# Third graph layer: mask and row maximum in one VectorE instruction per graph instead of two per group of four

## The edit

The mask multiply over the whole group and the maximum over the whole group are replaced by four instructions, one for each graph. Each multiplies the graph's 128 columns by the mask, writes the product back to `e2`, and delivers the row maximum to one column of `mx2`. The wait between mask and maximum goes, and a wait on the loads of the start is added. Leaky ReLU, shift, exponent and sum are as they were.

```diff
+    LEAST = -3e38
...
                 dve.scalar_tensor_tensor(e2[:], e2[:], ALPHA, e2[:], ALU.mult, ALU.max).then_inc(S("lr_ready"), 1)
+                dve.wait_ge(w_in, 16 * len(loads))
                 dve.wait_ge(S("lr_ready"), g + 1)
-                dve.tensor_tensor(e2[:], e2[:], bc(adj_n[:], GB), ALU.mult).then_inc(S("masked2"), 1)
-                dve.wait_ge(S("masked2"), g + 1)
-                dve.tensor_reduce(mx2[:], e2[:], AX_X, ALU.max).then_inc(S("max2_ready"), 1)
+                for b in range(GB):
+                    i = dve.tensor_tensor_reduce(e2[:, b, :], e2[:, b, :], adj_n[:], 1.0, LEAST, ALU.mult, ALU.max,
+                                                 mx2[:, b:b + 1])
+                i.then_inc(S("max2_ready"), 1)
```

## The program it belongs to

```python
# third layer; its input is relu(layernorm(x)), mask is adj (0 or 1)
h  = jnp.einsum('bnc,cf->bnf', x, W)
s1 = jnp.einsum('bnf,f->bn', h, a1)
s2 = jnp.einsum('bnf,f->bn', h, a2)
e  = jax.nn.leaky_relu(s1[:, :, None] + s2[:, None, :], negative_slope=0.2)
e  = e * mask[None, :, :]
att = jax.nn.softmax(e, axis=2)
h_prime = jnp.einsum('bij,bjf->bif', att, h)
return jax.nn.elu(h_prime + beta * h)
```

## The kernel as it stood

| what | value |
|---|---|
| time, median of 3 | 817.18 us |
| the profiled execution: its own time, and the span of its trace | 818.7 us, 816.9 us |
| busy over the span: PE, PEld, DVE | 719.8, 641.3, 671.3 us |
| busy over the span: ACT, POOL | 529.0, 505.1 us |
| granted TensorE clock, mean | 0.977 of full speed |
| third layer, roughly | 570 to 750 us of the span |

### Its profile

The page is one execution under the profiler, slowest core; times in us unless marked ns, Lnnn a source line. Parts: engine busy times, 40 slices in busy tenths (PEclk is TensorE's granted clock), DMA queues, the critical chain, the costliest instruction groups (busy, mean ns, idle before and its releaser), DMA issues.

```text
span 816.9 us, 18855 instructions
## 1 busy us (share of the span) xinstructions
PE 719.8 (88%) x6545; PEld 641.3 (79%) x6545; DVE 671.3 (82%) x1309; ACT 529.0 (65%) x870; POOL 505.1 (62%) x480
## 2 busy tenths in 40 slices
PE   5999999999689999999999999998788788767997
PEld 4888888888478888888888888887766677656997
DVE  4667667666768999999999999999399999968884
ACT  2745554554267777777777777787477778754662
POOL 1632323232278888889988888888255555546983
PEclk9999999999779999999999999999899999999999
DMA  7440000000000000000000000000000000001333
GB/s 223 154 148 32 0 0 0 0 0 0 2 1 2 1 0 0 0 0 0 0 0 0 0 0 0 0 0 0 1 1 0 0 0 0 0 1 53 123 108 128
DMA packets 20915, 19.97 MB, mean 24 GB/s; under 512 B 1696, under 2 KB 20768, under 8 KB 20896
## 3 DMA queue, kind: packets, MB, share of 16 engines
q1 hardware_dynamic: 20896, 19.73, 7.3%
HBM read 11.34 MB, written 8.39 MB: 24 GB/s over the span
## 4 chain that ended last, share of the span: by engine, by line
PE 47%; issue 22%; DVE 16%; ACT 6%; POOL 6%; DMA 2%; SPq 1%; DVEq 0%; POOLq 0%; ACTq 0%
PE ps L241 14%; PE ps L333 12%; PE ps L373 6%; PE ps L362 5%; DVE h_lo L691 4%; PE ps L465 3%; PE ps L523 3%; POOL rstd L1105 2%; DVE xs L791 2%; PE ps L386 2%; DVE st L567 2%; ACT h_t L880 2%; ACT h_hi L884 2%; PE ps L256 2%; DMA xs<-in_x_dram 2%
## 5 line engine op out<-in xcount | busy, mean ns | idle before, releaser
L1149 POOL TENSOR_TENSOR pr<-wstage,mx 128x1024 f32<-128x1024 f32 x64 | 120.9, 1900 | 42.6 <-DVE mx L686 42.6
L1156 POOL TENSOR_TENSOR pr<-pr,rinv 128x1024 f32<-128x1024 f32 x64 | 120.1, 1899 | 7.2 <-DVE rinv L702 7.2
L874 ACT ACTIVATE xn<-xs,nmr,rstd 128x256 f32 (+1 forms) x192 | 99.2, 590 | 7.0 <-POOL nmr L1108 7.0
L678 DVE TENSOR_TENSOR wstage<-ps,maskb 128x1024 f32<-128x1024 f32 x64 | 76.2, 1212 | 23.2 <-PE ps L362 23.2
L567 DVE BATCH_NORM_STATS2 st<-xs 128x6 f32 (+1 forms) x256 | 89.4, 411 | 4.8 <-DMA xs<-in_x_dram 4.1
L1100 POOL TENSOR_TENSOR veps<-mv,eps_c 128x4 f32<-128x4 f32 x64 | 25.6, 400 | 105.8 <-DVE mv L574 105.8
L927 ACT ACTIVATE pr<-pr 128x1024 f32<-128x1024 f32 x64 | 67.7, 1060 | 20.6 <-POOL pr L1149 20.5
L922 ACT ACTIVATE pr_t<-ps 128x512 f32<-128x512 f32 x128 | 69.5, 597 | 16.4 <-PE ps L373 16.4
L686 DVE TENSOR_REDUCE mx<-wstage 128x8 f32<-128x1024 f32 x64 | 76.2, 1211 | 0.6
L695 DVE TENSOR_REDUCE sums<-pr 128x8 f32<-128x1024 f32 x64 | 75.1, 1194 | 0.0
L373 PE MATMUL ps<-ident,pr 128*128 128x128 f32 x512 | 69.9, 280 | 3.5 <-POOL pr L1156 1.9
(11 more groups left out here) (154 smaller groups left out, 2048.0 us busy)
## 6 DMA issues: line engine op xcount, KB each, us to landing
xs<-in_x_dram SPq DMA_DIRECT2D x16, 512.0 KB, 3.4
out_dram<-xs SPq DMA_DIRECT2D x15, 512.0 KB, 3.0
out_dram<-xs SPq DMA_DIRECT2D x2, 256.0 KB, 2.2
wq<-in_L_gnn_Wq_dram SPq DMA_DIRECT2D x1, 256.0 KB, 3.6
wk<-in_L_gnn_Wk_dram SPq DMA_DIRECT2D x1, 256.0 KB, 3.9
wv<-in_L_gnn_Wv_dram SPq DMA_DIRECT2D x1, 256.0 KB, 3.9
w_o<-in_L_gnn_Wo_dram SPq DMA_DIRECT2D x1, 256.0 KB, 5.5
wstage<-in_L_gnn_Wq_dram SPq DMA_DIRECT2D x1, 256.0 KB, 5.7
```

The costliest lines, as they stand in the source:

```text
L678: dve.tensor_tensor(sc[:, b2], ps[:, 0:R, b2 * C * N:(b2 + 1) * C * N].rearrange("p r (f n) -> p r f n", f=C), maskb[:].unsqueeze(1).unsqu ...
L874: i = act.activation(xn[:, b, :], xg(g, b, 1), ACT.Identity, bias=nmr[:, 0, b:b + 1], scale=rstd[:, 0, b:b + 1])
L1149: pool.tensor_tensor(pr[:, half, b2].rearrange("p r f n -> p (r f) n"), sc[:, b2].rearrange("p r f n -> p (r f) n"), bcol(mx[:, b2, :], N) ...
L1156: pool.tensor_tensor(t, t, bcol(rinv[:, 2 * half + b2, :], N), ALU.mult).then_inc(S("prob_ready"), 1)
```

## Timing with the edit

Change in run time: -0.78%.

The changed kernel takes 811.51 us (median of 4 runs, 810.67 to 812.79) where the kernel before took 817.48 us in the same session (817.05 to 818.64): a ratio of 0.9922, 95% interval [0.9907, 0.9936], or 6.0 us less. The profiled execution took 811.56 us, its span is 809.7 us. The granted clock is the same in both profiles, 0.977.

A forecast was written before the change was run, and what follows sets the result against it. The prediction took VectorE to bound the third layer; replacing 1.33 us of mask and maximum by 1.13 us saves 0.20 a group, 3.2 us over 16 groups, giving 814 us, range 808 to 823.

The forecast's parts named there:

- The step that said the third layer runs at VectorE's pace: Third layer: VectorE busy 48.76 of 50 us, about 9 us a group; a shorter mask and maximum shortens the period, 16 times.
- The step that priced a 128-column instruction by its pitch: VectorE's four new instructions: pitch about 0.19 us, full duration 0.27; four cost 0.77 us, saving 0.56 a group before deliveries.
- the delivery of the maximum: Row maximum from each new instruction: priced like batch-norm aggregates, 0.09 us each, making the four cost 1.13 us a group.
- The term left unsized, the added wait: Added wait on the long finished loads, with the removed semaphore: said to weigh nothing that could be sized.
- The strongest way to slower: No overlap on VectorE: 0.27 us plus 0.154 delivery per graph, 1.70 a group, 823 us in all; slower given 0.37.
- the forecast's 0.20 us a round: Predicted saving in each third-layer group, with the four instructions at 1.13 us against 1.33 now; 3.2 us in all.

## Looking back

### Why the time fell, and fell further than forecast

The forecast was 814 us, with 808 to 823 as its range; the time fell from 817.48 to 811.51 us, faster as forecast and inside the range. The main cause: one pass of VectorE over the 512 columns, with the wait ahead of it, is gone from each of 16 rounds. From the leaky ReLU to `h_lo` VectorE now needs 1.69 us where it needed 2.05, and the rest of the round is unchanged: 6.95 and 6.77 us in turn before, 6.93 and 6.77 after. So the round fell by 0.36 us (8.91 to 8.55).

- The step that said the third layer runs at VectorE's pace, and that the loops of TensorE and ScalarE pass through the same two steps, so that shortening them shortens the round, was right, and both halves were needed. In every second round VectorE waits up to 0.2 us for scores that come over TensorE and ScalarE from `h_lo`, in the other rounds for nothing but its own queue; the shortened step lies in both paths. A filler that holds VectorE's queue for 0.33 us, put in behind the row maximum and `h_lo`, brought the time to 816.66 us and the round to 8.79 us. Coming earlier with the maximum and `h_lo` is therefore not enough by itself. A saving that leaves them late was not tried.
- The step that priced a 128-column instruction by its pitch, the distance from its start to the start of the next, was right in kind and a little low: it said 0.19 us apart and 0.27 us long. The fused ones without delivery hold the queue 0.82 / 4 = 0.205 us each, and with delivery they are 0.288 us long. Cutting alone, four plain multiplies in place of one, cost 0.20 us a round and made the kernel 0.28% slower.
- The term that was mis-sized is the delivery of the maximum. The forecast gave each a share of 0.09 us in the queue, as for the batch-norm aggregates, 0.37 us a round. It does come as an instruction of its own, 82 ns long, but it starts together with the next instruction and costs 0.01 us, 0.04 a round; without the deliveries the kernel took 810.82 us.
- The term left unsized, the added wait, is not nothing: the fused step's first instruction starts 0.11 us later behind the leaky ReLU than the multiply did. With the wait alone put into the kernel before, 0.075 us of it showed in the trace; no change of the time showed (ratio 0.9991 [0.9982, 1.0001]).
- The strongest way to slower, in which each instruction's full length and a delivery of 0.154 us count, would have made the step 1.70 us; it is 0.86.

Put right one by one, the forecast's 0.20 us a round gains 0.33 by the delivery, and loses 0.05 by the pitch (0.82 in place of 0.77 for four) and 0.11 by the later start: 0.37, against 0.36 measured. The direction did not hang on these errors, but they partly cancel: with the delivery alone put right it would have been 0.53 us a round.

The sum in VectorE's queue, by starts: 1.33 us for multiply and maximum; 0.20 more for cutting in four; 0.67 less for fusing, which is the second pass with its wait (1.53 to 0.86); 0.11 to 0.12 more for the later start. That leaves 0.35 us less.

The Trainium skill, VectorE: DVE Perf Modes, section "Two Vector instructions with no wait between them", counts an instruction that writes out its accumulator as two; the trace agrees, 64 of each kind. The same page, section "Rules for kernel authors", advises for chained operations not to fuse and to keep the number of instructions low; here VectorE ran 96 instructions more and the kernel was 0.78% faster, so the measurement decides against it for this case.

### What to carry to other kernels

Price short VectorE instructions by the distance between their starts, not by their durations: here 128 columns were 0.288 us long and held the queue 0.21 us, and a small read behind them was all but free. Fusing pays by the passes over the data that it removes, here 0.67 us for 512 columns with the wait between the passes, and cutting the work to make it fit the fused form costs a part of that, here 0.20 us. Before counting a saving, see by a filler whether the queue that it comes from sets the round, and look whether a second path stands close behind it: here one was less than 0.2 us away, and the saving was paid in full because the step lay in both.

### What was not expected of the hardware

The accumulator read of 82 ns started together with the next fused instruction and lengthened the queue by only 0.01 us. A second wait that had long been met, put between two dependent VectorE instructions, still showed as 0.075 us of idle time in each round.
